# One comparison of 768 columns and eight counting products of 96 in each digit of a threshold search

## What was changed

The three comparisons of a digit become one instruction over three times 256 columns, with one semaphore increment. The 24 products of 32 columns, eight for each comparison, become eight of 96 columns, each taking one tile's flags for all three candidates.

```diff
                 with pe.Fori(0, DIGITS // 3) as i3:
                     for d in range(3):
-                        for k in range(3):
-                            pe.wait_ge(S["cmp"], 9 * i3 + 3 * d + k + 1)
-                            last = count(cmp[:, k], bank(3)[:, k * BE:(k + 1) * BE])
+                        pe.wait_ge(S["cmp"], 3 * i3 + d + 1)
+                        for j in range(TB):
+                            last = nc.tensor.matmul(bank(3)[:, 0:3 * BE].rearrange("p (k b e) -> p k b e", k=3, b=B), ones[:],
+                                                    cmp.rearrange("p k (b j e) -> p k b j e", b=B, j=TB)[:, :, :, j, :],
+                                                    start=j == 0, stop=j == TB - 1)
                         last.then_inc(S["count"], 1)
...
                 with dve.Fori(0, DIGITS // 3) as i3:
                     for d in range(3):
                         i = 3 * i3 + d
-                        for k in range(3):
-                            nc.vector.tensor_tensor(bje(cmp[:, k]), bje(probs), over_tiles(cand[:, k].bitcast(fp32)),
-                                                    ALU.is_ge).then_inc(S["cmp"], 1)
+                        nc.vector.tensor_tensor(cmp.rearrange("p k (b j e) -> p (k b) j e", b=B, j=TB),
+                                                bje(probs).rearrange("p b j e -> p (b j e)").rearrange("p (o x) -> p o x", o=1)
+                                                .broadcast_to([P, 3, BTE]),
+                                                cand.bitcast(fp32).rearrange("p k (b o e) -> p (k b) o e", b=B, o=1)
+                                                .broadcast_to([P, 3 * B, TB, E]), ALU.is_ge).then_inc(S["cmp"], 1)
```

## The program it belongs to

```python
k = int(EXPERT_CAPACITY * t / e)              # 256 of the 1024 tokens of a batch, for each of 8 experts
scores = jnp.einsum('ntd,ed->nte', x, gate_w)
probs = jax.nn.softmax(scores, axis=-1)
g, m = jax.lax.top_k(probs.transpose(0, 2, 1), k)
xin = x[batch_idx, m]
...
out = jnp.zeros((n, t, d), dtype=x.dtype).at[batch_idx, m].add(out_tok)
```

## Where the time went without the edit

| | value |
|---|---|
| time, median of three runs | 2039.17 us |
| profiled execution: its own time / its span | 2037.25 us / 2035.5 us |
| TensorE matmul busy | 1782.8 us (88%) |
| VectorE busy | 1667.2 us (82%) |
| ScalarE busy | 1323.5 us (65%) |
| granted TensorE clock, mean over the span | 0.903 of full speed |
| granted TensorE clock, 838 to 915 us, first routing stage | 0.52 |
| VectorE busy, 838 to 915 us | 52.53 us of 77.00 |
| TensorE matmul busy, 838 to 915 us | 28.00 us of 77.00 |

### One profiled run, no edit

How to read it: one execution, slowest core, us unless ns; L and a number is a source line. 1 busy time by engine, 2 the same in 40 slices (tenths; PEclk the granted TensorE clock), 3 DMA queues, 4 the chain that set the end, 5 groups by cost and what they waited for, 6 DMA issues and landing times.

```text
span 2035.5 us, 41161 instructions
## 1 busy us (share of the span) xinstructions
PE 1782.8 (88%) x16471; PEld 716.5 (35%) x16501; DVE 1667.2 (82%) x2420; ACT 1323.5 (65%) x2461; POOL 356.5 (18%) x507
## 2 busy tenths in 40 slices
PE   2879999999999976439996799999999999845998
PEld 1512222222222234328884122222222222434886
DVE  8899999999999748754447999999999997574443
ACT  2529999999999931102225399999999999300221
POOL 5210000000000003027651100000000000004763
PEclk9859999999999965659998599999999999656999
DMA  1115111111111120304432161111111111321443
GB/s 54 63 42 213 44 39 41 41 39 33 39 41 41 42 64 0 85 15 96 93 82 76 40 221 41 34 40 41 41 37 33 41 41 46 89 56 36 95 93 73
DMA packets 116237, 121.14 MB, mean 60 GB/s; under 512 B 21204, under 2 KB 77140, under 8 KB 116055
## 3 DMA queue, kind: packets, MB, share of 16 engines
q1 hardware_dynamic: 102742, 105.50, 16.5%
q0 software_dynamic: 13312, 13.12, 4.2%
HBM read 63.53 MB, written 45.88 MB: 54 GB/s over the span
## 4 chain that ended last, share of the span: by engine, by line
DVE 66%; PE 29%; issue 2%; ACT 2%; POOL 1%; DMA 0%; DVEq 0%; SPq 0%; POOLq 0%; ACTq 0%
DVE mx L1202 54%; PE ps L979 6%; PE ps L990 6%; PE ps L1004 4%; PE ps L797 3%; PE ps L910 2%; PE ps L781 1%; PE ps L878 1%; PE ps L787 1%; DVE hn L1094 1%; PE ps L875 1%; PE ps L738 1%; PE ps L736 1%; DVE r L1345 1%; DVE bn L1058 1%
## 5 line engine op out<-in xcount | busy, mean ns | idle before, releaser
L1202 DVE TENSOR_REDUCE mx<-ps 128x1 f32<-128x1024 f32 x1024 | 1165.7, 1213 | 5.7 <-PE ps L781 5.4
L654 ACT ACTIVATE r<-ps 128x512 f32<-128x512 f32 x2048 | 1098.1, 597 | 28.7 <-PE ps L787 14.0
L781 PE MATMUL ps<-kl,ql 48*128 48x512 bf16 x2048 | 640.2, 395 | 29.9 <-DVE ps L1197 13.2
L787 PE MATMUL ps<-ql,kl 51*128 51x512 bf16 x2048 | 638.2, 385 | 1.4 <-ACT r L654 1.3
L797 PE MATMUL ps<-r 128*16 128x256 f32 x8192 | 629.1, 385 | 0.0
L683 ACT ACTIVATE r<-ps 128x1024 f32<-128x1024 f32 x64 | 65.5, 1023 | 384.9 <-PE ps L979 384.9
L781 PEld LDWEIGHTS ps<-kl,ql 48*128 48x128 bf16 x2048 | 114.4, 95 | 471.1 <-DVE mx L1202 394.1
L797 PEld LDWEIGHTS ps<-r 128*16 128x16 f32 x8192 | 141.9, 94 | 390.3 <-ACT r L654 188.8
L368 POOL CAST mp<-mx 128x16 bf16<-128x16 f32 x64 | 12.6, 196 | 1107.3 <-ACT r L654 1027.1
L319 POOL DMA_INDIRECT r<-token_rows,r x128 | 125.4, 980 | 169.0 <-DVE r L1354 130.6
L787 PEld LDWEIGHTS ps<-ql,kl 51*128 51x128 bf16 x2048 | 127.6, 94 | 60.9 <-ACT r L654 59.6
(11 more groups left out here) (153 smaller groups left out, 1287.0 us busy)
## 6 DMA issues: line engine op xcount, KB each, us to landing
r<-in_w_dram SPq DMA_DIRECT2D x64, 256.0 KB
ql<-q_parts SPq DMA_DIRECT2D x128, 96.0 KB
kl<-k_parts SPq DMA_DIRECT2D x128, 96.0 KB
r<-r SPq DMA_DIRECT2D x64, 128.0 KB
contexts<-r SPq DMA_DIRECT2D x256, 32.0 KB
q_parts<-r SPq DMA_DIRECT2D x8, 768.0 KB, 3.5
k_parts<-r SPq DMA_DIRECT2D x8, 768.0 KB, 6.7
q_parts<-r SPq DMA_DIRECT2D x8, 512.0 KB, 4.6
```

The costliest lines, as they stand in the source:

```text
L654: nc.scalar.activation(exps_of(kt, i)[:, h * HALF:(h + 1) * HALF], ring_bank(c), ACT.Exp).then_inc(S["c_free"], 1)
L781: return nc.tensor.matmul(bank(2 * (u % 2) + h), QL[rows_of, slot, qt * P:(qt + 1) * P], KL[rows_of, slot, h * HALF:(h + 1) * HALF], start ...
L787: nc.tensor.matmul(ring_bank(c), KL[rows_of, slot, kt * P:(kt + 1) * P], QL[rows_of, slot, h * HALF:(h + 1) * HALF], start=True, stop=True ...
L1202: nc.vector.tensor_reduce(mx[:, par, i * TB + qt:i * TB + qt + 1], bank(2 * (u % 2), 2), AX, ALU.max, negate=True).then_inc(S["a_free"], 1)
```

## Forecast, written ahead of the run

Bound in the search: VectorE and TensorE in turn, 30 digits about 80 us. Saving 0.15 us against counting of 0.9 to 1.1 for 0.49 gave most likely 0.32 us a digit, 9 us in all: 2048 us, range 2030 to 2063.

## Measured

The kernel needs nearly the same time, 0.43% more.

The changed kernel took 2040.18 us (median of 20 runs, 2036.05 to 2049.81), the kernel before 2031.26 us (20 runs in the same sessions, 2025.61 to 2045.18). The ratio is 1.0043, 95% interval 1.0025 to 1.006: a small loss, as forecast. The forecast, 2048 us, was worked out from a time before of 2039.17 us, 7.9 us above the median of the 20 runs; its ratio, 2048 / 2039.17 = 1.0043, is that of the measurement. That both agree to the fourth decimal is luck, since the interval reaches from 5 to 12 us of loss. The profiled execution took 2044.93 us, with a span of 2043.2 us.

A forecast was written before the change was run, and what follows sets the result against it.

The forecast's parts named there:

- a chain of VectorE and TensorE in turn: Threshold search: the two engines alternate, 2.61 us a digit, 30 digits about 80 us, all on the path setting the end.
- One comparison of 768 columns at 0.95 us: Comparing in each digit: one comparison replaces three lasting 1.10 us together, saving 0.15 us.
- counting would take 0.9 to 1.1 us behind the comparison: Counting in each digit: eight wide products plus handing over need 0.9 to 1.1 us where 0.49 us stand.
- The net of 0.3 to 0.5 us: Each search digit: saving and longer counting together make it grow by 0.3 to 0.5 us, most likely 0.32.
- the growth forecast, 9 us: Both threshold searches: 30 digits grow by 9 us in all, a small loss under half a per cent.
- the stated 80 to 110: Counting after the change: the pace in ns of the eight products of 96 columns, the last taking about 0.26 us.
- about 38 ns apart: Counting before the change: the pace of the 24 narrow products, which last 1.07 us.
- the way to a clear loss: Counting: wide products don't overlap, 288 ns each, adding about 1.7 us a digit, near 2090 us; slower by over 1% 0.14.
- a clear gain: Each search digit: would need 0.7 us saved, more than the 0.49 us VectorE spends waiting; faster by over 1% 0.05.

## Looking back

### Why the prediction was right, and which step in it was not

The main cause of the loss: the single comparison lets no product start before all 768 columns are compared, so the counting of the first two candidates, which used to run beside the comparing, now stands behind it. For one digit that put 0.42 us on the chain (from the comparison's end to the update's start 0.91 us in place of 0.49), and the single comparison gave 0.14 us back. The kernel lost 0.43% (2031.26 to 2040.18 us, interval 0.25 to 0.6%). With that overlap alone taken away from the kernel before, by one moved wait, a digit of the search grew from 2.61 to 3.04 us and the kernel lost 0.53% (interval 0.27 to 0.79%).

Point by point, for one digit:

- That the digit is a chain of VectorE and TensorE in turn, wholly on the path that sets the end: right. The two searches grew from 81.6 to 90.1 us, 8.5 us, and the medians differ by 8.9.
- One comparison of 768 columns at 0.95 us in place of 1.10, a saving of 0.15: right. It took 0.96 us, and with all counting held back until the comparing is over a digit took 3.04 us with three comparisons and 2.90 with one, 0.14 less. Of the 420 ns of one comparison about 0.15 us don't grow with its columns (420 ns less 256 columns at 1.04 ns each), but two such shares aren't saved, since the three comparisons already started 0.34 us apart and lasted 1.10 us together, not 1.26. The Trainium skill's page "VectorE: DVE Perf Modes", in the section on the TRN2 errata, gives (N + 151) / 0.96 ns for an fp32 tensor_tensor add; an estimate by that page is 957 ns for 768 columns. For this comparison, which isn't an add, the trace's median is 957 ns too.
- That counting would take 0.9 to 1.1 us behind the comparison in place of 0.49: right, 0.91 us measured. The waiting of VectorE for the counts rose from 4.8 to 11.2 us a search, 0.43 us a digit.
- The net of 0.3 to 0.5 us, most likely 0.32: 0.28 measured (2.61 to 2.89 us). The prediction's own steps add up to 0.26 to 0.46 us (0.9 to 1.1, less 0.49, less 0.15), which it rounded up, so the measurement is within the sum and near its lower end. Over 30 digits that sum leaves 6 us open; that the growth forecast, 9 us, met the 8.9 of the medians so closely is luck, that it is a small loss of this cause is not. The wide products started 80 ns apart from the second on, the lower end of the stated 80 to 110, and the first gap was 62 ns.
- That the narrow products ran "about 38 ns apart": wrong. This came from dividing the 1.07 us that 24 products lasted by their number, as if TensorE had been the limit. Released all at once the same 24 products last 0.82 us, 27 ns apart. In the kernel before TensorE paused twice a digit, by about 0.10 us, between groups of eight for the next comparison, and the pauses don't show as idle since earlier products are still running. How far the forecast rested on it isn't known, as the prediction doesn't say which rows its pace of 80 to 110 ns for the wide products comes from: 38 and the 73 ns by which a wide product lasts longer are 111, so the upper end may rest on it; the lower end is what was measured. The experiments' expectations did rest on it, and were 0.25 us a digit too high wherever 24 products stood behind the comparison.
- That products of 96 columns might not overlap and cost 288 ns each (the way to a clear loss): they overlap. The trace has 278 ns for one and 0.82 us for eight.
- That a clear gain would need more than "the 0.49 us that VectorE now spends waiting for the counts": a misreading, though without effect. VectorE sat idle for 0.33 us of the 0.49; in the rest it worked on the base update.

The wider products turned out to be worth nothing here: with either kind of comparison, eight products of 96 columns and 24 of 32 columns last 0.82 us, and the digit is 3.04 us with either of them behind three comparisons, and 2.89 and 2.90 us behind one. At the lower clock level (granted 0.50) the start-to-start time follows the columns: 27 ns for 32 columns, 80 for 96, from the second product on. The Trainium skill's page "TensorE: Matmul & The Clock Gate", section "Back-to-back issue gap", gives N / 1.2 ns at that level as the gap of products by themselves, which as an estimate is 26.7 and 80 ns, and says that in a stream of weight loads and products both set the spacing. Here the trace agrees with the first, though each of these products loads its weights anew.

So the change took away 0.14 us a digit that counted (two starts of a comparison) and 16 products that didn't, and put 0.42 us of counting on the chain. What a version would take that keeps the overlap and still has fewer instructions wasn't tried.

### What to carry to other kernels

Where two engines pass work to each other in a short loop, the number of pieces sets how much of the second engine's work is hidden: merging the pieces saves starts, and exposes the second engine's work on all pieces but the last, as far as it was hidden. In this case, with three pieces, that was a loss; whether two pieces would pay wasn't tried. Price both from the rows: the time from the end of the first engine's last piece to the start of whatever waits for the result (here 0.49 us) against what it will be when all of it stands there (0.91 us). And before a "duration / count" is taken for a pace, see whether the engine was held up between the pieces: look at when each piece started.

### What the runs showed that was not expected

- The busy time of TensorE, which joins matmul records that overlap, hid its waits. Twenty-four products that paused twice for VectorE appear as 1.07 us busy with no idle time between them, because a product lasts 0.19 us and the pauses are about 0.1 us; the same products without pauses are 0.82 us. The Trainium skill's page "Perfetto Trace Analysis", section "Identifying the Most-Contended Engine", says that matmul busy time is a poor measure of how near TensorE is to its limit, since pipelined products look smaller in a trace. Here it read 16.0 us a search where the same products took 12.4 us with the pauses gone, so it erred on the high side.
- A third of the instructions for the same columns gave the same time to within 0.01 us on TensorE, with the weights loaded again for each product: 240 products and loads fewer in a search changed the digit by at most 0.01 us.
- The first search starts anywhere from 828 to 842 us in the five profiled executions, though the program ahead of it is the same in all of them. What moves it stays open. The single span can't show a change of 9 us here; the lengths of the stretches do.
